# A decoder's first loop: the squared distances to the splats, and the read of them, one step sooner

### What is the reference?

```python
def _L0_attn_ref(x, Wq, Wk, Wv, Wo, splat_positions, splat_scales, splat_importance, We, be, Wt, bt, Wd, bd, Wg, bg):
    ...
    scores = jnp.einsum('bqhd,bkhd->bhqk', q, k) * Dh ** (-0.5)
    attn = jax.nn.softmax(scores, axis=-1)
    std_out = jnp.einsum('bhqk,bkhd->bqhd', attn, v).reshape(B, N, D)
    x2 = jnp.sum(x * x, axis=-1, keepdims=True)
    s2 = jnp.sum(splat_positions * splat_positions, axis=-1)
    d2 = jnp.maximum(x2 + s2[None, None, :] - 2.0 * jnp.einsum('bnd,sd->bns', x, splat_positions), 0.0)
    scales = jnp.maximum(jnp.abs(splat_scales), 1e-06)
    infl = jnp.exp(-0.5 * d2 / (scales * scales)) * jnp.abs(splat_importance)
    total = jnp.maximum(jnp.sum(infl, axis=1), 1e-08)
    gathered = jnp.einsum('bns,bnd->bsd', infl, x) / total[..., None]
    enc = jax.nn.relu(gathered @ We + be)
    trans = jnp.einsum('bsd,sde->bse', enc, Wt) + bt
    dec = trans @ Wd + bd
    flow = jnp.einsum('bns,bsd->bnd', infl, dec) * jax.nn.sigmoid(x @ Wg + bg)
    out = (0.6 * std_out + 0.4 * flow) @ Wo
...
x = _layernorm(x + _L0_attn_ref(x, ...), axis=-1)
```

### Which lines change?

The offset of `distances` (PE: two matmuls of 64 x 256 into the bank `d2`) goes from -5 to -6, that is from step 3 to step 2 of the period, behind `k0`. The offset of `read_distances` (DVE: adds the splats' norm, clips at 0, writes to SBUF, releases the bank) goes from -4 to -5, from step 4 to step 3, behind `project_out`, whose DVE part adds `y` to `x` and takes the statistics. `influence0` (ACT, the exponential of the distances) stays at -3.

```diff
@@ -427,7 +427,7 @@
             (-11, "load"), (33, "store"), (-8, "q0"), (-6, "k0"), (-4, "q1"), (-2, "k1"), (5, "gather"),
-            (-5, "distances"), (-4, "read_distances"), (-3, "influence0"), (2, "influence"),
+            (-6, "distances"), (-5, "read_distances"), (-3, "influence0"), (2, "influence"),
             (-10, "project_x"), (1, "vg"), (3, "influence_tm"), (7, "encode"),
```

### Where does the old version spend its time?

How to read it: one execution, slowest core, us unless ns; L and a number is a source line. 1 busy time by engine, 2 the same in 40 slices (tenths; PEclk the granted TensorE clock), 3 DMA queues, 4 the chain that set the end, 5 groups by cost and what they waited for, 6 DMA issues and landing times. The chain is left out here.

```text
span 1947.3 us, 42771 instructions
## 1 busy us (share of the span) xinstructions
PE 1701.9 (87%) x15099; PEld 1295.2 (67%) x15099; DVE 1374.0 (71%) x4606; ACT 1189.2 (61%) x2858; POOL 1037.9 (53%) x1590
## 2 busy tenths in 40 slices
PE   7999999986899999999999999999769999589930
PEld 4666666653677777777777777776546667479930
DVE  7778888852767788888888888898557876521127
ACT  3656666641688777777787777776215776244412
POOL 4476666753245566555666666666421432165365
PEclk8999999985889999999999999999867998589975
DMA  2000000001200000000000000000000000335322
GB/s 59 6 12 15 15 16 15 12 8 34 63 1 2 1 4 4 9 7 8 7 9 6 8 7 2 5 4 9 6 24 15 27 21 15 97 68 75 60 63 83
DMA packets 57819, 43.95 MB, mean 23 GB/s; under 512 B 13952, under 2 KB 50186, under 8 KB 57482
## 3 DMA queue, kind: packets, MB, share of 16 engines
q1 hardware_dynamic: 52330, 30.11, 5.3%
q0 software_dynamic: 4608, 9.45, 3.3%
q10 hardware_dynamic: 672, 1.67, 0.2%
HBM read 26.52 MB, written 13.63 MB: 21 GB/s over the span
## 5 line engine op out<-in xcount | busy, mean ns | idle before, releaser
L2249 POOL TENSOR_SCALAR probs<-probs,rsums 128x128 f32<-128x128 f32 (+1 forms) x512 | 208.7, 426 | 307.7 <-DVE rsums L2146 306.9
L1045 POOL TENSOR_SCALAR at_least<-magnitudes,candidates 128x512 bf16<-128x512 f32 x128 | 198.3, 1564 | 144.8 <-DVE candidates L934 144.8
L2130 DVE CUSTOM_DVE_ANT_0 probs<-dist,pq,nmin 128x128 f32<-128x128 f32 (+1 forms) x512 | 181.3, 409 | 76.2 <-PE pq L1605 75.8
L1870 ACT ACTIVATE probs<-probs,low 128x130 f32<-128x130 f32 (+1 forms) x512 | 227.7, 461 | 6.1 <-DVE low L2130 5.9
L1005 DVE TENSOR_REDUCE negmax<-ps_scores 128x4 f32<-128x1024 f32 x128 | 156.2, 1220 | 46.7 <-PE ps_scores L621 44.9
L796 ACT ACTIVATE pT<-ps_scoresT 128x1024 f32<-128x1024 f32 x128 | 131.1, 1024 | 54.7 <-PE ps_scoresT L630 46.3
L2140 DVE COPY pT<-pq 128x384 f32<-128x384 f32 x256 | 130.2, 550 | 4.1 <-PE pq L1620 4.1
L1783 ACT ACTIVATE qn<-pq 128x512 f32<-128x512 f32 x128 | 77.1, 603 | 82.0 <-PE pq L1462 80.3
L1605 PE MATMUL pq<-k1T,q1T 64*128 64x128 f32 (+1 forms) x1024 | 119.0, 351 | 0.3 <-ACT k1T L1798 0.2
L3263 POOL DMA_INDIRECT m_x<-token_rows,m_idx_put x80 | 75.8, 947 | 79.5 <-DVE m_idx_put L3193 33.4
L3215 DVE COPY m_y<-pm 128x256 f32<-128x256 f32 x40 | 17.0, 425 | 139.3 <-PE pm L3101 139.3
(11 more groups left out here) (531 smaller groups left out, 5246.4 us busy)
## 6 DMA issues: line engine op xcount, KB each, us to landing
expert_answers<-m_y SPq DMA_DIRECT2D x40, 128.0 KB, 1.9
m_w<-in_L_ffn_moe_w_dram SPq DMA_DIRECT2D x16, 256.0 KB, 5.9
x<-in_x_dram SPq DMA_DIRECT2D x16, 128.0 KB, 2.1
x_mid<-x SPq DMA_DIRECT2D x16, 128.0 KB, 1.8
y<-x_mid SPq DMA_DIRECT2D x16, 128.0 KB, 2.2
x_mid<-y SPq DMA_DIRECT2D x16, 128.0 KB, 1.8
cx<-x_mid SPq DMA_DIRECT2D x8, 256.0 KB, 2.9
token_rows<-c_hn SPq DMA_DIRECT2D x8, 256.0 KB, 2.0
```

The costliest lines, as they stand in the source:

```text
L1045: pool.tensor_scalar(at_least[:, a, :], mags[:, 512 * (a // 2):512 * (a // 2) + 512], cf[:, a:a + 1], None, ALU.is_ge).then_inc(mask_ready ...
L1870: ins = act.activation(probs[:, a, keys_nulls(i, w)], probs[:, a, keys_nulls(i, w)], ACT.Exp, bias=low[:, a, i:i + 1], scale=-1.0, accum_o ...
L2130: ins = dve.tensor_tensor_reduce(probs[:, a + t, keys(i, w)], dist[:, (1 - t) * P:N], ps[:, t * P:t * P + w], slopes[h], nmin[u][:, t, h:h ...
L2249: ins = pool.tensor_scalar(probs[:, a + t, keys(i, w)], probs[:, a + t, keys(i, w)], rsums[:, a + t, i:i + 1], 1.0, ALU.mult, ALU.mult)
```

### What were the times without the change?

| what | value |
|---|---|
| time, median of 3 runs | 1953.7 us (1946.32 to 1954.22) |
| profiled execution: time, span | 1949.09 us, 1947.3 us |
| mean granted PE clock over the span | 0.913 |
| 200 to 300 us: PE, DVE, ACT, POOL busy; clock | 94.33, 83.56, 63.89, 69.63 us; 1.00 |
| 300 to 400 us: PE, DVE, ACT, POOL busy; clock | 94.91, 83.90, 63.56, 68.55 us; 1.00 |
| PE's longest waits from 200 to 400 us | rows (L577) 3.3 us in 3, cross_out (L614) 3.0 us in 4, scores (L621) for DMA 2.1 us in 3 |

### What was expected?

The prediction took the tensor engine to bound the first loop. Twelve waits of 0.78 us added 9.4 us to 1953.7 us, giving 1963 us, range 1950 to 1972; without the wait, the filled gap alone would give about 1951 us.

### Faster or slower?

Slower: a run takes 1.2% more time than it did.

The changed kernel takes 1972.05 us (median of 10 runs, 1958.39 to 1980.07) against 1948.56 us before (10 runs, 1938.09 to 1956.45): ratio 1.0123, 95% interval 1.0089 to 1.0156. It is slower by 23.5 us, where 9.4 us had been forecast, and the time lies just above the range of 1950 to 1972 us. (The forecast was counted from 1953.7 us, the median of three runs; ten runs put the kernel before at 1948.56 us, so the miss is larger than the two times alone suggest.) The profiled execution took 1966.04 us, with a span of 1964.3 us, 17.0 us more than the profiled one of before.

What follows compares the result with a forecast made beforehand.

Steps and rivals of the forecast that it cites:

- What bounds the loop: First loop: the tensor engine PE bounds it, busy about 94% of each 100 us at full granted clock, DVE 84%.
- The main cause, named ahead: Step 4: a planned-bank tie makes `q1` take the distances' bank and wait for their DVE read, in 12 batches.
- The size of the wait: `q1` in step 4 begins 0.79 us later without transforms, 0.77 us with them; 12 x 0.78 = 9.4 us.
- The filled gap: Head of step 3, batches without transforms: moved matmuls fill 0.72 us idle, saving perhaps 0.4 us; DVE's maximum the next limit.
- Nothing behind it has slack for PE to recover: Behind `q1`: PE cannot win back the waits, so all 12 x 0.78 = 9.4 us count.

### Why was the prediction too small: the wait was right, what it does to the clock was left out?

**What bounds the loop.** The prediction said that PE bounds the first loop, 94% busy at full clock. It held: whatever stopped PE, by 1 us or by 2 us a batch, lengthened the loop by most of that or more. In a batch without transforms GpSimd was as near a limit: its masks ended 0.05 us before the `count` matmuls that read them started.

**The main cause, named ahead.** The prediction said that with the distance matmuls in step 2 their PSUM bank is planned free at 3.6, in a tie with the bank of `y`; that the tie goes to the lower number, which is the distances' bank in every batch; and that the projection `q1` therefore waits for the DVE read, which stands behind the addition and the statistics. This is what happens. (`q1` projects `q` for the second half of the heads.) With the change the trace has PE waiting 1.08 and 0.91 us before `q1` in turn, in 12 batches. With the same stages but the planned hold raised from 1.6 to 1.7 steps, `q1` took the other bank, the wait vanished, and a pair of batches took 51.13 us instead of 52.57 (51.17 before). With the bank left and the read put ahead of the statistics it was 51.06. With the matmuls moved and the read left in step 4 the wait grew to 2.1 us and the kernel took 1999.2 us, ratio 1.0239. With the read moved alone the ratio was 0.9989 (0.9961 to 1.0016). The main cause of the measured loss is this bank wait: with it taken away and both stages left where the change puts them, the ratio went from 1.0123 to 1.0044 (bank) and 1.0043 (order of the read), so about 15 us of the 23.5 went with the wait. The change from batch four on alone, where all 12 waits are, gave 1.0088. In full-clock batches the wait accounts for 8.4 us; the rest of the 15 us fits the falls of PE's clock that come with it (below), though each ratio has an interval of some 7 us on either side.

On these waits the Trainium skill bears, "PSUM — Partial Sum Buffer", section "Engine vs sequencer instructions": matmuls start and complete in program order. The trace agrees: `q1` waited 1.08 us for one bank, and nothing that stood behind it on PE started sooner, the `count` matmuls next (at 273.01, for another bank).

**The size of the wait.** The prediction priced it at 0.79 us in a batch without transforms and 0.77 us in one with them, 12 x 0.78 = 9.4 us. Measured where the clock stays full, the two batches grew by 0.56 us (23.67 to 24.23) and 0.84 us (27.50 to 28.34), 0.70 a batch, 8.4 us in all. That term was mis-sized by 1 us only. The growth in the first kind of batch is less than the 1.08 us that PE waits there: 0.4 us of it PE waits for GpSimd's masks instead, once the wait before `q1` is gone.

**The filled gap.** The prediction let the moved matmuls fill 0.72 us at the head of step 3 and save perhaps 0.4 us every other batch, with DVE's maximum as the next limit. With the planned hold at 1.7 steps, so without the wait, the saving was 0.04 us a pair: one step later PE waited up to 0.4 us for GpSimd's masks. They had stood 0.05 us from being the limit in the kernel before. The next limit was another than the one named, and nearer.

**The step that failed.** The sum ended with the waits: behind "Nothing behind it has slack for PE to recover" the prediction had no term for PE's clock, neither for falls that come with the waits nor for the first batches. Before, from 100 to 400 us, the granted clock was 0.99, with two short falls; with the change 0.96, with five. Four of the five began 0.2 to 4.6 us behind the end of a `q1` wait (the fifth 1.6 us behind another wait of PE, of 0.76 us, before the cross term's matmuls). A fall of 3.4 us made its batch 1.2 to 1.7 us longer, one of 6.8 us 2.6 us.

In the profiled executions the loop's 21.9 us more are: 0.4 before the first maximum; 5.4 in the first three batches, where the clock sat at 0.50 from 27 to 45 us instead of 0.91; 8.4 of waits in the 12 batches from 3 to 14, and 7.1 more in the same batches, nearly all of it the falls (five made their batches 9.6 us longer than full-clock ones, two had made them 2.8 us longer before); 0.6 in the tail. Behind the loop 4.9 us came back. The timed runs differ by 6.5 us more than the profiled pair, and in which part isn't seen.

How much of the falls is due to the waits, the other profiled executions tell, one of each kernel, all from 100 to 400 us. The five without the wait (the kernel before; the read moved alone; the hold of 1.7; the read put ahead of the statistics; the change in the first four batches only) had two or three falls and a clock of 0.98 to 0.99. The two with waits of about 1 us (the change; the change from batch four on) had five each and 0.96. The one with waits of 2.1 us had 0.92. So falls come without these waits too, but fewer. Over a whole execution the mean granted clock of the timed runs doesn't separate them: 0.906 with the change (12 runs), 0.906 and 0.907 with the wait removed (10 each), 0.910 before (25). The 7.1 us is thus the figure of one pair of executions.

The Trainium skill, "TensorE: Matmul & The Clock Gate", section "A second HAM failure mode: psum-queue depth-cycling", tells of a kernel whose matmul engine pauses briefly and often as it goes through PSUM banks, so that the clock swings between its two levels and throughput is lost in between. The profiled executions here agree: with a pause of about 1 us for a bank in every batch, there were five falls from 100 to 400 us, and without it two or three.

**What stays open.** The two kernels with both stages moved and the wait removed (by the planned hold of 1.7, or by the read put ahead of the statistics) are still 0.44% and 0.43% slower, with intervals clear of 1. Where the clock stays full their pairs of batches run as fast as before. In the profiled executions their loss is in the first batches (25.7 us instead of 21.2 for the first, at the low clock) and in falls at other places than before. Changing only batches 0 to 3 gave 1.0028 (0.9993 to 1.0063), which fits. But one execution with the old order in these batches had the low clock there as well, up to 33 us and again from 36 to 60 us. That the new order makes it likelier is what the ratios suggest; why PE's clock comes back at 27 us in one execution and not in the other was not isolated. A tempting reason is the hole that the moved distances leave in the first batch's step 3, where PE waits 1.04 us for the score maximum. It begins at 27.95 us, though, about 1 us later than the moment at which the clock came back in the kernel before, and up to that moment both traces show PE busy without a gap from about 20.1 us. And in the execution with the old order PE is shown busy for all 3.00 us from 27 to 30 us, at a clock of 0.50. So the hole can't be the whole reason, and the cause of the low clock at the start stays open.

### What carries over to other kernels?

Where buffers are handed out by a plan made ahead, moving one stage changes who waits for whom elsewhere: follow the allocation again, ties included, and for each opening ask when the last reader of that buffer really finishes on its own queue. Both ways to remove the wait are cheap, a planned hold slightly longer so that the late bank isn't chosen, or the releasing read ahead of the statistics. Neither made the move worth its while here: both kernels stayed 0.4% slower than the one before. And where PE runs at full clock, a sum that ends with the new waits can be too small: here 8.4 us of waits came with 7.1 us more in the same batches, in the one pair of executions that shows it. Before a gap is filled, look for the limit that stands right behind it, on every engine: here it was 0.05 us away.

### What did the runs show of the hardware that was not expected?

With new pauses of PE of about 1 us in every batch of some 26 us, the granted clock fell to 1.2 GHz five times in 300 us, in each of two profiled kernels; without them it fell two or three times, in each of five. With pauses of 2.1 us every pair of batches from batch 5 on had two falls, and the mean was 0.92. Once low at the start, the clock stayed at 0.50 from 27 to 45 us while PE was busy 15.57 us of these 18; in the kernel before it was back at 27 us, with PE busy 14.31 us of the same 18. And in the profiled execution of the kernel changed from batch four on, PE is shown busy for all of the 10 us from 40 to 50 us, with the clock at 0.50:

```profile
40.00:50.00 10.00, 10.00 (x66) 7.50 (x67) 6.34 (x15) 2.58 (x6) 3.60 (x3) 0.50 0.02 5
```
